# Row shifts of the softmax: one transposition and ten 32-row products in place of ones times diagonals

**Profiler page.** One profiled execution on the slowest core, in us unless ns is written; L12 is line 12 of the kernel. 1 busy time (PEld: TensorE's weight loads), 2 busy tenths in 40 slices (PEclk: granted clock), 3 DMA queues, 4 the chain that ended last, 5 costly groups with the idle time before them and its releaser, 6 DMA issues.

```text
span 498.5 us, 9143 instructions
## 1 busy us (share of the span) xinstructions
PE 426.2 (85%) x2797; PEld 351.2 (70%) x2797; DVE 298.9 (60%) x1059; ACT 222.8 (45%) x405; POOL 314.0 (63%) x576
## 2 busy tenths in 40 slices
PE   3999989989999999999999999887996199999300
PEld 3988868768786787787787887765884187777200
DVE  7666677676677664667975747961668044444171
ACT  2315546455365544463544464443454044444222
POOL 3426675774874777674677888784376767774331
PEclk9689999999999999999999999997999589999855
DMA  8800074464900000000001012020011111111152
GB/s 290 260 0 2 21 263 152 163 226 135 263 3 0 13 17 11 7 2 1 7 18 59 16 55 60 17 65 21 18 44 50 43 43 55 49 54 39 36 174 63
DMA packets 25645, 35.09 MB, mean 70 GB/s; under 512 B 2944, under 2 KB 15648, under 8 KB 25600
## 3 DMA queue, kind: packets, MB, share of 16 engines
q1 hardware_dynamic: 20736, 25.13, 15.4%
q0 software_dynamic: 3520, 7.29, 4.7%
q10 hardware_dynamic: 1344, 2.10, 1.2%
HBM read 18.64 MB, written 15.87 MB: 69 GB/s over the span
## 4 chain that ended last, share of the span: by engine, by line
PE 68%; DVE 9%; issue 7%; POOL 6%; ACT 4%; DMA 3%; DVEq 0%; POOLq 0%; SPq 0%; ACTq 0%
PE ps_o L1132 7%; PE ps_sT L1296 7%; PE ps_sT L1119 7%; PE ps_sT L1078 7%; PE ps_sT L1077 7%; PE ps_sT L1076 6%; PE ps_rows L1094 5%; PE ps_t L1076 3%; PE ps_t L1077 2%; PE ps_t L1078 2%; PE ps_sT L1306 2%; PE ps_rows L1306 2%; PE ps_rows L1076 2%; DVE row_scratch L751 2%; PE ps_rows L1077 2%
## 5 line engine op out<-in xcount | busy, mean ns | idle before, releaser
L751 DVE CUSTOM_DVE_ANT_0 row_scratch<-ps_rows,causal_row 128x256 bf16<-128x256 f32 (+3 forms) x256 | 110.3, 487 | 58.6 <-PE ps_rows L1094 58.2
L598 ACT ACTIVATE p<-ps_sT,p_bias 128x512 f32<-128x512 f32 x64 | 44.0, 687 | 110.5 <-PE ps_sT L1119 110.5
L453 POOL TENSOR_SCALAR_AFFINE_SELECT p<-p 128x256 f32<-128x256 f32 x128 | 50.1, 417 | 52.9 <-ACT p L599 52.5
L1078 PE MATMUL ps_sT<-t_hi,xt_lo 128*128 128x512 f32 (+3 forms) x256 | 83.1, 325 | 0.0
L1077 PE MATMUL ps_sT<-t_lo,xt_hi 128*128 128x512 f32 (+3 forms) x256 | 82.9, 324 | 0.0
L1076 PE MATMUL ps_sT<-t_hi,xt_hi 128*128 128x512 f32 (+3 forms) x256 | 81.6, 319 | 0.2 <-ACT p L598 0.2
L1119 PE MATMUL ps_sT<-diag,onesr 128*128 128x512 f32 (+1 forms) x192 | 73.2, 381 | 4.2 <-POOL diag L471 4.2
L470 POOL TENSOR_TENSOR diag<-ident,shift 128x512 fp32r<-128x512 f32 x64 | 66.6, 1041 | 5.0
L742 DVE SCALAR_TENSOR_TENSOR t_lo<-ps_t,t_bias,t_hi 128x512 fp32r<-128x512 f32 x64 | 47.8, 748 | 33.1 <-ACT t_hi L592 33.1
L592 ACT ACTIVATE t_hi<-ps_t,t_bias 128x512 fp32r<-128x512 f32 x64 | 44.0, 688 | 46.5 <-PE ps_t L1078 46.5
L523 POOL DMA_INDIRECT expert_rows<-y_s,z_in x39 | 38.3, 982 | 32.7 <-ACT y_s L651 30.2
(11 more groups left out here) (240 smaller groups left out, 795.7 us busy)
## 6 DMA issues: line engine op xcount, KB each, us to landing
slots<-z_lo SPq DMA_DIRECT2D x8, 1040.0 KB
w_raw<-in_w1T SPq DMA_DIRECT2D x8, 256.0 KB, 2.8
w_rows<-in_w SPq DMA_DIRECT2D x8, 256.0 KB, 3.1
w_s<-in_w2T SPq DMA_DIRECT2D x8, 256.0 KB, 5.3
b_b<-hidden_biases SPq DMA_DIRECT2D x4, 512.0 KB, 3.8
slots<-z_hi SPq DMA_DIRECT2D x8, 195.0 KB
wkT<-in_wkT SPq DMA_DIRECT2D x2, 516.0 KB, 7.0
wqT<-in_wqT ACTq DMA_DIRECT2D x2, 512.0 KB, 5.7
```

What stands on the lines that cost most here:

```text
L453: ins = pool.affine_select(out=view, in_=view, compare_op=ALU.is_ge, fill=0.0, base=0, pattern=[[0, 2], [1, P]], channel_multiplier=-1)
L751: ins = dve.tensor_tensor_reduce(row_scratch[:, bk, at:at + n], ps_rows[:, bk, at:at + n], causal_row[:, N - n:N], 1.0, 2 * MASKED, ALU.ad ...
L1078: return pe.matmul(dst, lhs[1], rhs[0], start=False, stop=stop)
```

**Old kernel.**

- median of 3 runs: 501.63 us (495.39 to 502.85)
- profiled execution, its own time: 500.47 us
- its span in the profile: 498.5 us
- mean granted TensorE clock: 0.937
- TensorE (PE) busy: 426.2 us, 85%
- VectorE (DVE) busy: 298.9 us, 60%
- ScalarE (ACT) busy: 222.8 us, 45%
- GpSimd (POOL) busy: 314.0 us, 63%
- chain that ended last: PE 68%, DVE 9%, issue 7%, POOL 6%, ACT 4%
- ones times diagonals, L1119: 192 products, 73.2 us busy, 381 ns mean
- TensorE idle before them, for GpSimd's L471: 4.2 us
- diagonals on GpSimd, L470: 64 of 1041 ns, 66.6 us

**Reference program.**

```python
A = jnp.einsum('bhnd,bhmd->bhnm', q, k) / jnp.sqrt(Dm)
A = jnp.where(tril, A, -jnp.inf)
A = jax.nn.softmax(A, axis=-1)
sa = jnp.einsum('bhnm,bhmd->bnhd', A, v).reshape(Bm, Nm, Dm)
x = _layernorm(x + sa @ Wp + bp)
...
gates = top-2 of softmax(_ln(x) @ router_w.T + router_b), normalised
out = sum over experts of gates * (gelu(_ln(x) @ W1.T + B1) @ W2.T + B2)
x = _layernorm(x + out)
```

**Patch.** GpSimd writes the four shift columns of a head three times, at columns 0, 32 and 64 of a tile that is otherwise zero. TensorE transposes this tile into an unused part of the third score bank, ScalarE copies the result to SBUF as f32r rows, and ten products of 32 rows and 128 columns add them to the scores: the stationary operand selects one row of its group, and the group (partitions 0, 32 or 64) goes by the key tile, so that consecutive products mostly use different row groups and different banks.

```diff
--- before.py
+++ after.py
@@ -23,7 +23,7 @@
 
 LEVELS = [(2 * b * N - E * (P - 1)) // P for b in (B - 2, B - 1)] + [NK]
 KF = NK - LEVELS[-2]
-V_ALL_AT = 2 * TB * N + 2 * (JT + 1) * P + 4 * JT + 4 * JT + 3 * N // 2 + N + 8 * JT + H + NT * H
+V_ALL_AT = 2 * TB * N + (JT + 3) * P + 4 * JT + 4 * JT + 3 * N // 2 + N + 8 * JT + H + NT * H
 SLOTS = 128 * 152
 ZW = D + 2
 NZ = 10
@@ -202,10 +202,12 @@
 
         m_all = sb("m_all", [P, H, 2, D], f32r, early)
         t_s = [sb("t_hi", [P, TB, N], f32r, early), sb("t_lo", [P, TB, N], f32r, early)]
-        diag = [sb(f"diag{p}", [P, JT + 1, P], f32r, early) for p in range(2)]
+        tile_of_row = sb("tile_of_row", [P, JT, P], f32r, early)
+        shift_cols = sb("shift_columns", [P, 2, JT, VS], f32, early)
+        shift_rows = sb("shift_rows", [P, P], f32r, early)
         row_max = sb("row_max", [P, 4, JT], f32, early)
         row_tot = sb("row_tot", [P, 2, JT], f32, early)
-        shift = sb("shift", [P, 2, JT], f32, early)
+        early_pad = sb("early_pad", [P, 2, JT], f32, early)
         row_scratch = sb("row_scratch", [P, 3, N], bf16, early)
         o_s = sb("o_s", [P, N], f32, early)
         o_inv = sb("o_inv", [P, 4 * JT, 2], f32, early)
@@ -241,6 +243,7 @@
         banks = [ps_rows[:, i, :] for i in range(3)] + [ps_sT[:, i, :] for i in range(3)] + [ps_t[:, :], ps_o[:, :]]
         sT = ps_sT[:].rearrange("p a n -> p (a n)")[:, 0:SC]
         spare_bank = banks[2]
+        shift_bank = banks[5][:, 2 * P:3 * P]
 
 
         s_const = sem("const_ready")
@@ -267,7 +270,8 @@
 
         s_t, s_thi, s_tlo = sem("t_ready"), sem("t_hi_ready"), sem("t_lo_ready")
         s_rows, s_spare, s_max = sem("row_scores_ready"), sem("spare_bank_read"), sem("row_max_ready")
-        s_shift, s_diag = sem("shift_steps"), sem("diag_ready")
+        s_shift, s_shift_c, s_shift_ps, s_shift_r = sem("shift_steps"), sem("shift_columns_ready"), sem("shift_rows_in_bank"), sem("shift_rows_ready")
+        s_rowsel = sem("tile_of_row_ready")
         s_exp0 = sem("exp_of_first_bank_ready")
         s_sT, s_exp, s_mask = sem("scoresT_ready"), sem("exp_ready"), sem("mask_ready")
         s_seen = sem("exp_seen_by_pool")
@@ -435,13 +439,18 @@
             pool.affine_select(out=order[:], in_=order[:], compare_op=ALU.is_ge, fill=0.0, base=-1,
                                pattern=[[1, E], [-1, E]], channel_multiplier=0).then_inc(s_const, 1)
 
+            link(pool.memset(shift_cols[:], 0.0))
+            link(pool.memset(tile_of_row[:].bitcast(f32), 0.0))
+            for i in range(3):
+                ins = pool.affine_select(out=tile_of_row[:], in_=tile_of_row[:].bitcast(f32), compare_op=ALU.not_equal, fill=1.0, base=-VS * i,
+                                         pattern=[[-1, JT], [0, P]], channel_multiplier=1)
+                link(ins) if i < 2 else ins.then_inc(s_rowsel, 1)
+
             def bias_product(e):
 
                 pool.wait_ge(s_w1r_in, 16 * e + 16)
                 pool.tensor_tensor(w1_rows[:], w1_rows[:], e_rows[:, e, :].unsqueeze(1).to_broadcast([P, HC, D]),
                                    ALU.mult).then_inc(s_lb, 1)
-
-            ident_b = ident[:].unsqueeze(1).to_broadcast([P, JT, P])
 
             def mask_probabilities(g):
 
@@ -460,15 +469,12 @@
                 pool.wait_ge(s_max, g + 1)
                 if h == 0:
                     pool.wait_ge(s_sdve, dve_done(J_V + 2 * b + 1))
-                wait(pool, s_shift, 2 * g - 2)
+                wait(pool, s_shift_ps, g - 1)
                 c = c_s[:, b * JT:(b + 1) * JT, h]
                 pool.tensor_tensor(row_tot[:, q, :], row_max[:, g % 4, :], c, ALU.add).then_inc(s_shift, 1)
-                pool.wait_ge(s_shift, 2 * g + 1)
-                pool.tensor_tensor(shift[:, q, :], c, row_tot[:, q, :], ALU.subtract).then_inc(s_shift, 1)
-                pool.wait_ge(s_shift, 2 * g + 2)
-                wait(pool, s_sT, g - 1)
-                pool.tensor_tensor(diag[q][:, 0:JT, :], ident_b, shift[:, q, :].unsqueeze(2).to_broadcast([P, JT, P]), ALU.mult)
-                pool.tensor_tensor(diag[q][:, JT, :], ident[:], shift[:, q, JT - 1:JT].to_broadcast([P, P]), ALU.mult).then_inc(s_diag, 1)
+                pool.wait_ge(s_shift, g + 1)
+                of_three = [t.unsqueeze(1).to_broadcast([P, 3, JT]) for t in (c, row_tot[:, q, :])]
+                pool.tensor_tensor(shift_cols[:, q, 0:3, 0:JT], of_three[0], of_three[1], ALU.subtract).then_inc(s_shift_c, 1)
 
             def both_rstd(b):
 
@@ -598,6 +604,10 @@
                 act.activation(p32[:, g % NP, 0:N], sT[:, 0:N], ACT.Exp, bias=p_bias[:], scale=float(D) ** -0.5).then_inc(s_exp0, 1)
                 act.activation(p32[:, g % NP, N:SC], sT[:, N:SC], ACT.Exp, bias=p_bias[:], scale=float(D) ** -0.5).then_inc(s_exp, 1)
 
+            def save_shift_rows(g):
+                act.wait_ge(s_shift_ps, g + 1)
+                act.activation(shift_rows[:], shift_bank, ACT.Copy).then_inc(s_shift_r, 1)
+
             def save_half(n):
                 act.wait_ge(s_pv, 2 * n + 2)
                 wait(act, s_oT, n)
@@ -684,6 +694,7 @@
                             first_norm(b * JT + j)
                 if k == G - 1:
                     tileT_hi(0)
+                save_shift_rows(k)
                 if k in PREP_AT:
                     w1_hi(PREP_AT[k])
             tileT_hi(1)
@@ -744,7 +755,7 @@
 
             def row_maxima(g):
                 dve.wait_ge(s_rows, g + 1)
-                wait(dve, s_diag, g - 3)
+                wait(dve, s_shift_c, g - 3)
                 for j in (1, 0, 2, 3):
                     bk, at = R_AT[j]
                     n = (j + 1) * P
@@ -1102,21 +1113,24 @@
                 if g == 0:
                     pe.wait_ge(s_sdve, dve_done(JOBS - 1))
                 wait(pe, s_exp0, g)
-                tiles = diag[g % 2][:].rearrange("p j n -> p (j n)")
-
                 for key_tiles in ((0,), (1, 3), (2,)):
                     if 1 in key_tiles:
                         wait(pe, s_exp, g)
+                        pe.wait_ge(s_shift_c, g + 1)
+                        pe.transpose(shift_bank, shift_cols[:, g % 2].rearrange("p i j -> p (i j)"), ident[:]).then_inc(s_shift_ps, 1)
+                    elif 2 in key_tiles:
+                        pe.wait_ge(s_shift_r, g + 1)
                     for m in key_tiles:
                         n = (JT - m) * P
                         q0 = m * P
                         three(sT[:, T_AT[m]:T_AT[m] + n], [w[:, b * N + q0:b * N + q0 + P] for w in xt],
                               [w[:, g % TB, q0:N] for w in t_s], start=(m == key_tiles[0]), stop=False)
-                    if 0 in key_tiles:
-                        pe.wait_ge(s_diag, g + 1)
-                    m = key_tiles[0]
-                    n = sum(JT - m for m in key_tiles) * P
-                    ins = pe.matmul(sT[:, T_AT[m]:T_AT[m] + n], onesr[:], tiles[:, m * P:m * P + n], start=False, stop=True)
+                if g == 0:
+                    pe.wait_ge(s_rowsel, 1)
+                for m, j in ((0, 0), (1, 1), (2, 2), (0, 1), (1, 2), (2, 3), (0, 2), (1, 3), (0, 3), (3, 3)):
+                    group = slice(VS * (m % 3 if m < 3 else 1), VS * (m % 3 if m < 3 else 1) + VS)
+                    at = T_AT[m] + (j - m) * P
+                    ins = pe.matmul(sT[:, at:at + P], tile_of_row[group, j, :], shift_rows[group, :], start=False, stop=(m, j) in ((0, 3), (3, 3), (2, 3)))
                 ins.then_inc(s_sT, 1)
 
             def values(n):
```

**Predicted.** TensorE was taken to bound the kernel in the attention stage. Per head 0.84 us added against 0.65 removed, or 12 us over 64 heads, less 4 us of waits, made 8 us more: 510 us, range 493 to 545.

**After the run.** Change in run time: +3.5%.

| | before | after |
|---|---|---|
| median | 499.48 us (495.39 to 502.85, 4 runs) | 514.57 us (513.73 to 518.54, 4 runs) |
| ratio after / before | | 1.0354, 95% interval 1.0269 to 1.0439 |
| span of the profiled execution | 498.5 us | 516.4 us |

What follows compares the result with a forecast made beforehand.

Steps and rivals of the forecast that it cites:

- likeliest case: Whole kernel: 12 us added over 64 heads, less 4 us of waits, so 8 us slower, 510 us.
- TensorE bounds the stage, and what is added counts one for one: Attention stage: TensorE busy 68.3 of 70 us, so work added or removed there should count fully, 64 times.
- The products with the diagonals hold 0.65 us of the stream: Removed per head on TensorE: ones times the diagonals, 1,280 columns, at most 0.70 us, nearer 0.65.
- The ten products cost 0.5 us, if three row groups work side by side 0.44: Added per head on TensorE: ten 32-row products, 0.44 us side by side, 1.1 us one after another; 0.5 taken.
- Both changes of shape together, from full height to 32 rows and back, cost 0.24 us: TensorE's array changes shape twice a head: 0.24 us for both, from gaps at the values' 32-column products.
- GpSimd's relief returns 4 us: GpSimd's saved 1.4 us a head counts only where TensorE waits for a diagonal, 4.2 us in all.
- ScalarE's copy hides; no charge, save a few stalls where it has other copies: ScalarE's copy before the last key tile's products hides behind six products, about 0.85 us; charged nothing, save few stalls.

**Why the prediction was right, and where it was off.**

The forecast was 510 us, 493 to 545, with 0.42 on slower by over 2%; measured were 514.6 us, 3.5% more than before by the ratio of the runs. The forecast stood on the right side and its range held, but its likeliest case was too small: 8 us where the medians show 15. It lay 1.7% over the 501.6 us from which it was worked out, so by itself it was still within the 2%.

**Main cause.** The change takes GpSimd's work, which was hardly on the path, and pays for it on TensorE, which is: busy 68 of 70 us before and after. Three products of 1,280 columns together, about 0.60 us of TensorE's stream a head, are replaced by 0.88 us: 0.10 for the transposition, four rounds of 0.11 for the ten products, and 0.34 for turning the array from full height to 32 rows and back. The last term, the change of shape, decides the outcome. One 32-row product of zeros added to each head of the kernel before cost 0.45 us in the step; the whole kernel took 522.5 us, against 503.1 us with a full-height product in its place and 495.5 us without either. Without the last term the new way would need 0.54 us by this sum, less than the old one's 0.60; that is an estimate, since every kernel here with 32-row products also has the change of shape.

- *TensorE bounds the stage, and what is added counts one for one.* Right in the ordinary steps: they are 0.26 to 0.32 us longer, and the sum above gives 0.28. It does not hold in six steps around the router's work. There TensorE had waited 5.0 us for VectorE and now waits 0.8 us, so what was added went in part into these waits, and the six steps are 2.3 us shorter together.
- *The products with the diagonals hold 0.65 us of the stream.* Nearly: 0.60, being 0.24 + 0.24 + 0.12. The product after the second diagonal had a start 0.05 us late for its own sake, and keeps that delay without the diagonal (0.17 us between 256-column products where others are 0.12 apart).
- *The ten products cost 0.5 us, if three row groups work side by side 0.44.* They do: three started together at 211.42, and with all ten on one group the block went from 0.59 to 1.26 us and the kernel to 559.3 us. The pace within one group is a product each 0.11 to 0.13 us, like that of full-height products (1.07 us for ten), so fewer rows make no product shorter; side by side is all that the groups give. The Trainium skill, page "TensorEngine Tiling (Array Packing)", section "Key Properties", says that different tiles can load and multiply in parallel. The trace agrees, by the three products that start together.
- *Both changes of shape together, from full height to 32 rows and back, cost 0.24 us.* This is the step that was mis-sized: it is 0.34 us. The 0.24 had been taken from the waits before 32-column weight loads, 13.7 us over 56. These are gaps inside one block of products of one shape, and they stood there unchanged after (13.7 us, 56). The cost has to be read around a block: 0.09 us before it, as its first weights are not loaded ahead (issued at 211.41, where the score product had begun at 211.21); 0.05 us between its rounds (0.38 us in place of 0.33); 0.10 us between its last round and the row scores (0.21 in place of 0.11); and 0.10 us until the row scores' four products are back at their pace (0.68 us in place of 0.58 from their start to the fold). The Trainium skill, same page and section, says that a change of the tiling mode drains TensorE. The trace agrees in kind, by these late loads, and its size here is the 0.34 us.
- *GpSimd's relief returns 4 us.* Near in size: TensorE had waited 4.2 us for the diagonals, in four steps of a stretch where GpSimd also waits for loads of expert weights, and all of these waits are gone. The four steps are 3.8 us shorter although each also carries the new 0.3 us, so the gain is about 5 us, for 87 us of work taken from GpSimd. But it is not all due to the relief. With one 32-row product of zeros added a head, and GpSimd's work left as it was, the same waits fell from 4.2 to 1.4 us. A longer step of TensorE alone takes part of them away; how much of the 5 us is the relief's stays open.
- *ScalarE's copy hides; no charge, save a few stalls where it has other copies.* The stalls were foreseen, their price was missed. In ordinary steps the copy hides. But in six steps four other activations of 1.64 us together stand ahead of it on ScalarE, and TensorE waits 0.7 to 0.9 us for it, 5.0 us in all. These six steps grew by about 1 us more than the others, some 6 us together, which is more than the waits for GpSimd had cost.

Put together over the 56 steps of the trace that compare: 12.4 us from forty steps, 4.0 and 2.0 us from those with ScalarE's and the router's work, less 3.8 us where TensorE used to wait for GpSimd: 14.6 us. The predicted 8 us had 0.19 us a head where it is 0.28: 0.10 too little for the shape and 0.05 too much saved on the diagonals, less 0.06 too much for the ten products. Two terms that it put at nothing, the waits for ScalarE (about 6 us more) and those for VectorE (about 4 us less), nearly cancel, and that is luck.

**What to carry to other kernels.**

Count the changes of the array's shape before counting columns. Here one excursion to 32 rows and back cost 0.34 us, as much as some 725 columns at this kernel's 0.12 us for 256. Row groups have to save more than that in one block, and a single small product between full-height ones is better made full height (0.07 to 0.12 us in place of 0.41 to 0.47 us a step). Relief of an engine is worth about the waits that name it (87 us of GpSimd's work, 4.2 us of waits), and part of those go anyway once the engine that waits has more to do. A copy on which TensorE waits makes new waits where it stands behind longer work in its engine's queue (5.0 us here); that placing it ahead would avoid them was not run.

**What the runs showed of the hardware.**

The granted clock at the start differs between the two profiled executions. TensorE is busy all of the time from 20 to 30 us in both, and yet is at the lower level, 1.2 GHz (0.50), until about 30 us before the change and between 35 and 40 us after it. Windows before, and then after (length, busy us of PE, PEld, DVE, ACT, POOL, clock, DMA):

```profile
25.00:30.00 5.00, 5.00 (x21) 4.62 (x21) 2.10 (x10) 0.69 (x1) 0.00 (x0) 0.51 0.00 0
30.00:35.00 5.00, 4.76 (x31) 4.06 (x31) 4.96 (x28) 0.69 (x1) 1.80 (x4) 1.00 0.00 0
```

```profile
30.00:35.00 5.00, 5.00 (x22) 4.90 (x22) 3.71 (x22) 0.00 (x0) 0.41 (x2) 0.50 0.00 0
35.00:40.00 5.00, 5.00 (x29) 4.07 (x29) 2.40 (x9) 1.43 (x3) 0.41 (x2) 0.74 0.00 0
```

The eighth save of ScalarE comes 4.6 us later after the change (60.05 against 55.48), of which seven heads at 0.3 us explain 2; the rest goes with the longer stretch at the lower level. That is why the sums above are taken from the steps behind this point. The longer stretch is not bound to the change: the kernel before with one full-height product of zeros added a head is at the lower level from 30 to 35 us too.

```profile
30.00:35.00 5.00, 5.00 (x23) 4.81 (x23) 3.71 (x21) 0.00 (x0) 1.80 (x4) 0.50 0.00 0
```

The mean granted clock also differs from run to run of one kernel, and mostly with it the time. The kernel before was at 495.3 to 495.9 us in six runs with a mean clock of 0.947 or 0.948 and at 500.6 us in one with 0.938; the changed one was at 513.7 us with 0.942 and at 518.5 us, its profiled execution, with 0.936. In which stretch of those runs the clock was lower is seen only for the profiled ones.
